# A causal linear-attention loop: value products moved ahead of the loop, sines in three pieces, transposes and masks four tiles at a time

### What does this kernel compute?

```python
def _L0_attn_ref(x, kw1, kb1, kw2, kb2, qw1, qb1, qw2, qb2, vw, vb):
    key_phase = _encode_phase(x, kw1, kb1, kw2, kb2)      # tanh(tanh(x w1 + b1) w2 + b2) * PI
    query_phase = _encode_phase(x, qw1, qb1, qw2, qb2)
    value = jnp.einsum('bld,ed->ble', x, vw) + vb
    v_exp = value[:, :, None, :]
    mem_real = jnp.cumsum(jnp.cos(key_phase)[..., None] * v_exp, axis=1)
    mem_imag = jnp.cumsum(jnp.sin(key_phase)[..., None] * v_exp, axis=1)
    retrieved = jnp.sum(mem_real * jnp.cos(query_phase)[..., None]
                        + mem_imag * jnp.sin(query_phase)[..., None], axis=2)
    norm = jnp.sqrt(jnp.arange(1, L + 1, dtype=x.dtype) * K)[None, :, None]
    return retrieved / norm
...
h = h + _L0_attn_ref(_layernorm(h, axis=-1), ...)
```

### What does the change do?

The two blocks become one. All value products are issued right behind the last tanh layer's products, four tiles into one bank of two, and one VectorE addition per chunk writes them to a buffer for all 33 tiles. Fold and sine run in three pieces of 12, 12 and 9 tiles; the fold of a piece waits for the tanh results of its own chunks. Transposes and key-query products are prepared in chunks of four tiles, each chunk into one bank, ahead of the tile that uses them (two tiles at the first tile of a chunk, one at each of the next two, none at the last); one ScalarE copy and two VectorE mask operations then serve four tiles. In the loop TensorE issues the state's increment ahead of the output of the same tile.

The removed second block is cut here; it stands in full above.

```diff
@@ -327,6 +327,15 @@
             l1_mm, l1_done, l2_mm, l2_done, abs_done, feat_done = (
                 sem(n) for n in ("l1_mm", "l1_done", "l2_mm", "l2_done", "abs_done", "feat_done"))
             own = Chain("phase_vector")
+            val = sb(st, "val", [P, TILES, HALF])
+            keyT = sb(st, "keyT", [P, 2, BANK])
+            att = sb(st, "att", [P, 2, BATCH, BANK])
+            state = sb(st, "state", [P, 2, HALF])
+            v_mm, v_sb, kt_mm, kt_sb, a_mm, a_sb, m_mm, m_sb, o_mm, o_sb, st_zero = (
+                sem(n) for n in ("v_mm", "v_sb", "kt_mm", "kt_sb", "a_mm", "a_sb", "m_mm", "m_sb", "o_mm", "o_sb", "st_zero"))
+            ps_v, ps_kt, ps_a, ps_m, ps_o = ps[0:2], ps[0:2], ps[2:4], (ps[4], ps[7]), (ps[5], ps[6])
+            NC = len(CHUNKS)
+            SPANS = [slice(a * P, b * P) for a, b in PIECES]
             with nc.Block() as block:
                 v3 = lambda a: a[:, :, :].rearrange("p i (b f) -> p (i b) f", b=BATCH)
 
@@ -337,9 +346,49 @@
                         nc.vector.tensor_tensor(v3(cent)[:, g], v3(cent)[:, g], spread(stat[:, 2, g], g, FEAT), ALU.mult)\
                             .then_inc(ln1_done, 1)
                     for k in range(2):
-                        dve.wait_ge(l2_done, 2 * len(CHUNKS))
-                        nc.vector.scalar_tensor_tensor(fold_abs[k], feat[k][:, :], const("phase", 0, P, 0, 1), feat[k][:, :],
-                                                       ALU.mult, ALU.max).then_inc(abs_done, 1)
+                        nc.vector.memset(state[:, k, :], 0.0).then_inc(st_zero, 1)
+
+                    def add_bias(c):
+                        c0, w = CHUNKS[c]
+                        nt = w // P
+                        dve.wait_ge(v_mm, c + 1)
+                        nc.vector.tensor_tensor(val[:, c0 // P:c0 // P + nt, :], ps_v[c % 2][:, 0:w].rearrange("p (i f) -> p i f", f=HALF),
+                                                const("vb").unsqueeze(1).to_broadcast([P, nt, HALF]), ALU.add).then_inc(v_sb, 1)
+
+                    def mask(c):
+                        w = CHUNKS[c][1]
+                        if c >= 2:
+                            dve.wait_ge(o_mm, 4 * (c - 1))
+                        for b in range(BATCH):
+                            dve.wait_ge(a_mm, BATCH * c + b + 1)
+                            nc.vector.tensor_tensor(att[:, c % 2, b, 0:w].rearrange("p (t q) -> p t q", q=P),
+                                                    ps_a[b][:, 0:w].rearrange("p (t q) -> p t q", q=P),
+                                                    const("keep").unsqueeze(1).to_broadcast([P, w // P, P]), ALU.mult).then_inc(a_sb, 1)
+
+                    for p, span in enumerate(SPANS):
+                        dve.wait_ge(l2_done, 2 * min(3 * p + 3, NC))
+                        for k in range(2):
+                            nc.vector.scalar_tensor_tensor(fold_abs[k][:, span], feat[k][:, span], const("phase", 0, P, 0, 1),
+                                                           feat[k][:, span], ALU.mult, ALU.max).then_inc(abs_done, 1)
+                    for c in range(NC):
+                        add_bias(c)
+                    mask(0)
+                    dve.wait_ge(st_zero, 2)
+                    for j in range(TILES):
+                        if j < TILES - 1:
+                            dve.wait_ge(m_mm, j + 1)
+                            if j >= 1:
+                                dve.wait_ge(m_sb, BATCH * j)
+                                dve.wait_ge(o_mm, j)
+                            for b in range(BATCH):
+                                f = slice(b * FEAT, (b + 1) * FEAT)
+                                nc.vector.tensor_tensor(state[f, (j + 1) % 2, f], state[f, j % 2, f], ps_m[j % 2][f, f], ALU.add)\
+                                    .then_inc(m_sb, 1)
+                        dve.wait_ge(o_mm, j + 1)
+                        nc.vector.scalar_tensor_tensor(hid[:, j, :], ps_o[j % 2][:, 0:HALF], const("inv_norm", 0, P, j, j + 1),
+                                                       hid[:, j, :], ALU.mult, ALU.add).then_inc(o_sb, 1)
+                        if j % 4 == 2 and j // 4 + 1 < NC:
+                            mask(j // 4 + 1)
 
                 @block.tensor
                 def _(pe):
@@ -370,6 +419,64 @@
                                 nc.tensor.matmul(ps[4 + n % 4][:, 0:w], const(name), hkq[:, (c - 1) % 2, k, 0:w],
                                                  start=True, stop=True).then_inc(l2_mm, 1)
 
+                    for c, (c0, w) in enumerate(CHUNKS):
+                        if c >= 2:
+                            pe.wait_ge(v_sb, c - 1)
+                        for t in range(w // P):
+                            last = nc.tensor.matmul(ps_v[c % 2][:, t * P:(t + 1) * P], normT[:, c0 + t * P:c0 + (t + 1) * P], const("vw"),
+                                                    start=True, stop=True)
+                        last.then_inc(v_mm, 1)
+
+                    def prepare(i):
+                        c, t = i // 4, i % 4
+                        tokens, columns = slice(i * P, (i + 1) * P), slice(t * P, (t + 1) * P)
+                        ends = t == 3 or i == TILES - 1
+                        if t == 0:
+                            pe.wait_ge(feat_done, 2 * piece_of(c) + 2)
+                            if c == 0:
+                                pe.wait_ge(v_sb, NC)
+                                pe.wait_ge(l2_done, 2 * NC)
+                            else:
+                                pe.wait_ge(a_sb, BATCH * c)
+                            if c >= 2:
+                                pe.wait_ge(kt_sb, c - 1)
+                        kt = nc.tensor.transpose(ps_kt[c % 2][:, columns], feat[0][:, tokens], const("ident"))
+                        if ends:
+                            kt.then_inc(kt_mm, 1)
+                        for b in range(BATCH):
+                            r = slice(b * FEAT, (b + 1) * FEAT)
+                            a = nc.tensor.matmul(ps_a[b][:, columns], feat[0][r, tokens], feat[1][r, tokens], start=True, stop=True)
+                            if ends:
+                                a.then_inc(a_mm, 1)
+
+                    for i in range(4):
+                        prepare(i)
+                    for j in range(TILES):
+                        c, t = j // 4, j % 4
+                        tokens, columns = slice(j * P, (j + 1) * P), slice(t * P, (t + 1) * P)
+                        if j < TILES - 1:
+                            pe.wait_ge(kt_sb, c + 1)
+                            if j >= 2:
+                                pe.wait_ge(m_sb, BATCH * (j - 1))
+                            nc.tensor.matmul(ps_m[j % 2][:, 0:HALF], keyT[:, c % 2, columns], val[:, j, :], start=True,
+                                             stop=True).then_inc(m_mm, 1)
+                        for i in ((4 * c + 4, 4 * c + 5), (4 * c + 6,), (4 * c + 7,), ())[t]:
+                            if i < TILES:
+                                prepare(i)
+                        if j == 0:
+                            pe.wait_ge(st_zero, 2)
+                        else:
+                            pe.wait_ge(m_sb, BATCH * j)
+                        if j >= 2:
+                            pe.wait_ge(o_sb, j - 1)
+                        o = ps_o[j % 2][:, 0:HALF]
+                        nc.tensor.matmul(o, feat[1][:, tokens], state[:, j % 2, :], start=True, stop=False)
+                        pe.wait_ge(a_sb, BATCH * (c + 1))
+                        for b in range(BATCH):
+                            f = slice(b * FEAT, (b + 1) * FEAT)
+                            last = nc.tensor.matmul(o[:, f], att[:, c % 2, b, columns], val[:, j, f], start=False, stop=(b == 1))
+                        last.then_inc(o_mm, 1)
+
                 @block.scalar
                 def _(act):
                     normalise_scalar(act, v3(cent), v3(work), stat, GROUPS, *ln1)
@@ -394,92 +501,17 @@
                                 nc.scalar.activation(feat[k][:, c0:c0 + w], ps[4 + n % 4][:, 0:w], ACT.Tanh, bias=const(name))\
                                     .then_inc(l2_done, 1)
 
-                    for k in range(2):
-                        act.wait_ge(abs_done, k + 1)
-                        nc.scalar.activation(feat[k][:, :], fold_abs[k], ACT.Sin, bias=const("phase", 0, P, 2, 3),
-                                             scale=const("phase", 0, P, 1, 2)).then_inc(feat_done, 1)
-
-
-            val = sb(st, "val", [P, 2, HALF])
-            keyT = sb(st, "keyT", [P, 2, P])
-            att = sb(st, "att", [P, 2, BATCH, P])
-            state = sb(st, "state", [P, 2, HALF])
...
+                    for p, span in enumerate(SPANS):
+                        for k in range(2):
+                            act.wait_ge(abs_done, 2 * p + k + 1)
```

(9 more changed lines are left out.)

### What did one profiled run look like?

One profiled execution on the slowest core, in us unless ns is written; L12 is line 12 of the kernel. 1 busy time (PEld: TensorE's weight loads), 2 busy tenths in 40 slices (PEclk: granted clock), 3 DMA queues, 4 the chain that ended last, 5 costly groups with the idle time before them and its releaser, 6 DMA issues. The chain is left out here.

```text
span 4052.3 us, 67013 instructions
## 1 busy us (share of the span) xinstructions
PE 3567.6 (88%) x23871; PEld 1233.7 (30%) x23871; DVE 3229.9 (80%) x3782; ACT 2797.4 (69%) x5310; POOL 371.8 (9%) x1426
## 2 busy tenths in 40 slices
PE   5496899999999999999999999999999999999813
PEld 1283322233223322232223222322232223322303
DVE  7347689877887789778986898789877987788786
ACT  3404478777777777777877788778877877787611
POOL 5000200010001000110011000100010001000000
PEclk8658799999999999999998999999999999999956
DMA  1103100000000000000000000000000000000001
GB/s 60 24 1 112 40 9 9 5 24 9 9 5 20 13 5 9 18 12 7 9 12 16 9 5 9 23 9 5 5 24 9 9 5 23 9 9 5 13 0 21
DMA packets 54344, 62.69 MB, mean 15 GB/s; under 512 B 21203, under 2 KB 48979, under 8 KB 52163
## 3 DMA queue, kind: packets, MB, share of 16 engines
q1 hardware_dynamic: 53987, 58.10, 4.9%
HBM read 41.67 MB, written 16.40 MB: 14 GB/s over the span
## 5 line engine op out<-in xcount | busy, mean ns | idle before, releaser
L1088 DVE TENSOR_REDUCE pmax<-ps_max 128x1 f32<-128x1024 f32 (+4 forms) x2398 | 2676.3, 1157 | 366.4 <-PE ps_max L1157 317.3
L1039 ACT ACTIVATE prob<-ps_ring 128x512 f32<-128x512 f32 x4488 | 2304.6, 609 | 495.3 <-PE ps_ring L1178 424.6
L1178 PE MATMUL ps_ring<-query,keys 51*128 51x512 f16 x4224 | 1385.4, 387 | 141.9 <-issue 35.3
L1191 PE MATMUL ps_ring<-prob,vhead 128*32 128x512 f32 x8976 | 1260.6, 630 | 0.1
L1157 PE MATMUL ps_max<-keys,query 48*128 48x512 f16 (+3 forms) x4800 | 1167.7, 346 | 6.0
L1178 PEld LDWEIGHTS ps_ring<-query,keys 51*128 51x128 f16 x4224 | 336.8, 94 | 1351.0 <-ACT prob L1039 1067.3
L1157 PEld LDWEIGHTS ps_max<-keys,query 48*128 48x128 f16 x4800 | 323.3, 94 | 215.0 <-DVE pmax L1088 146.7
L1191 PEld LDWEIGHTS ps_ring<-prob,vhead 128*32 128x32 f32 x8976 | 234.5, 111 | 350.4 <-ACT prob L1039 186.6
L1102 DVE TENSOR_REDUCE fsum<-ps_ring 128x68 f32<-128x272 f32 (+3 forms) x264 | 111.7, 423 | 225.5 <-PE ps_ring L1198 225.5
L1051 ACT ACTIVATE osum<-ps_ring 128x512 f32<-128x512 f32 (+3 forms) x264 | 157.5, 597 | 142.5 <-PE ps_ring L1191 141.4
L1043 ACT ACTIVATE query<-ps_ring 3x512 f16<-3x512 f32 x264 | 155.3, 588 | 123.6 <-PE ps_ring L1170 119.7
(11 more groups left out here) (200 smaller groups left out, 2044.1 us busy)
## 6 DMA issues: line engine op xcount, KB each, us to landing
query<-queries_scratch SPq DMA_DIRECT2D x402, 64.0 KB, 2.5
queries_scratch<-part SPq DMA_DIRECT2D x4, 2112.0 KB, 6.6
keys<-keys_scratch SPq DMA_DIRECT2D x36, 128.0 KB
keys<-keys_scratch SPq DMA_DIRECT2D x36, 64.0 KB
keys_scratch<-part SPq DMA_DIRECT2D x1, 2112.0 KB, 6.7
con<-packed_dram SPq DMA_DIRECT2D x1, 2068.0 KB, 9.6
x_sb<-x_dram SPq DMA_DIRECT2D x2, 1024.0 KB, 8.5
tokens_scratch<-acc SPq DMA_DIRECT2D x8, 256.0 KB, 2.0
```

The source lines that it names most:

```text
L1039: nc.scalar.activation(prob[:, n % NP, :], ps_ring[plan.bank_of[step]][:, :], ACT.Exp, scale=float(HD) ** 0.5 / PRODUCT).then_inc(exp_done, 1)
L1088: nc.vector.tensor_reduce(dst, src, AX.X, ALU.max).then_inc(max_read, 1)
L1178: last = nc.tensor.matmul(o, keys[0:KM, j * P:(j + 1) * P], queries_of(i)[0:KM], start=True, stop=(j < i))
L1191: last = nc.tensor.matmul(bank[32 * q:32 * q + 32, :], vhead[:, jj, :], prob[:, nblock[(ii, jj)] % NP, :], start=(jj < 4), stop=(jj + 4 > ii))
```

### How long did it take before?

| | before |
|---|---|
| time, median of 3 runs (us) | 4063.12 (4058.23 to 4066.38) |
| profiled execution, own time / span (us) | 4054.11 / 4052.3 |
| mean granted TensorE clock over the span | 0.92 |
| TensorE matmul busy (us) | 3567.6 |
| VectorE busy (us) | 3229.9 |
| ScalarE busy (us) | 2797.4 |

### Faster or slower?

Faster: a run takes 0.86% less time than it did.

| | before | after |
|---|---|---|
| median (us) | 4062.91 (4058.23 to 4066.38, 4 runs) | 4022.48 (4013.30 to 4038.61, 4 runs) |
| ratio, 95% interval | | 0.9914 (0.9894 to 0.9934) |
| profiled execution, own time / span (us) | 4054.11 / 4052.3 | 4038.61 / 4036.8 |
| mean granted TensorE clock over the span | 0.92 | 0.922 |

By the ratio the kernel is 0.86% faster, about 35 us; the two medians lie 40 us apart. The execution that was profiled is the longest of the four: its span is only 15.5 us shorter than the one before. Both sizes, 15.5 us and 35 us, have to be explained.

What follows compares the result with a forecast made beforehand. The prediction took TensorE at a granted clock of 0.50 to bound the loop. Value products, start and new waiting summed to about 14 + 2 - 2 = 14 us gained, giving 4047 us, range 4025 to 4056.

Steps and rivals of the forecast that it cites:

- what bounds the loop: Linear-attention loop: TensorE bounds it, busy 111.5 of 114 us at clock 0.50; VectorE (51.7 us) and ScalarE (9.5 us) set nothing.
- the value product's price: Loop: the value product leaves each tile's TensorE path, 33 x 0.42 = 13.9 us, moving into TensorE's 13 us idle before it.
- the start: Start of the loop, 191.3 us before: with folds and sines in pieces, between 1 us later and 4 us earlier.
- the ends of the loop: Before the first output: four tiles must be prepared, copied and masked, about 2 us of new waiting.
- The sum: Whole kernel: about 14 + 2 - 2 = 14 us gained, somewhat more if the clock stays up for the first tiles.
- The forecast's main term: Loop: value products taken out of the 33 tiles, 13.9 us gained.
- the rest stays bound by TensorE at the lower clock: Remaining loop work, 33 x 2.95 us: stays at the lower clock, since its mix of short products is nearly the same.
- The upper clock in the loop: Loop: TensorE, no longer idle before it, keeps the upper clock through it; some 50 us would go, one chance in ten.

### Why was the prediction right in direction and short in size?

The main cause of the gain is TensorE's time in the linear-attention loop, in two parts: each tile has less work (2.92 us instead of 3.37 at a granted clock of 0.50), and in some executions (seven of eleven, by their mean clock) part of the loop runs at 1.00, where a tile takes 1.78 us. The first part, with an earlier start and shorter last tiles, moved the loop's end from 304.75 to 282.35 us; the second moved it on to 266.27 us in the one of three traced executions that had it. Some 6 to 7 us are lost again behind the loop, most of them at the lower clock.

- **Right, at the lower clock: what bounds the loop.** The prediction said that TensorE sets the loop and that VectorE and ScalarE set nothing. In the trace of the change at the lower clock TensorE is busy for all of the 20 us from 200 to 220 us, and moving the value products alone, with masks and copies still tile by tile, gave a tile of 2.95 us, within 0.03 us of the whole change. Larger masks and copies bought almost nothing per tile.
- **Right: the value product's price.** 33 x 0.42 = 13.9 us was forecast; the tile fell by 0.45 us, 33 x 0.45 = 14.9 us.
- **Right: the start.** The loop was to start between 1 us later and 4 us earlier; it started 2.6 us earlier (188.96 against 191.60), when the last bias addition ended. This is what the pieces are worth: with whole folds and the value products behind them the loop started at 196.6 us.
- **Mis-sized: the ends of the loop.** About 2 us of new waiting were taken off, because four tiles must be prepared before the first output; it was 1.3 us (6.9 us from the loop's start to the first output, before 5.6 us). Nothing was put down for the last tiles, which have nothing left to prepare: the last five outputs took 8.2 us (273.79 to 282.00) where they took 16.1 us before (288.27 to 304.40), and the smaller tile explains only 5 x 0.45 = 2.3 us of these 7.9 us. This is why the stage gave 22.4 us, 4.9 us more than tile and start together.
- **Missed: behind the loop.** The sum took every microsecond of the stage for one of the span. The rest of the kernel took 3753.3 to 3754.5 us in three traces of the change and 3747 us in two of the kernel before, so an execution with the loop at the lower clock gained 15.5 us (4052.3 to 4036.8). That matches the 14 to 16 us that were forecast only because these two errors nearly cancel, which is luck. The forecast's main term alone shows it best: with nothing but the value products moved, the loop ended 10.1 us earlier and the kernel took 4053.1 us against 4053.8 us (ratio 0.9992, 0.9982 to 1.0002): in its trace, of the longest of ten executions, 15 us more lay behind the loop. What goes with these losses is the granted clock: TensorE had 460 to 461 us at 0.50 behind the loop before, 469 to 470 us in the change and 493 us with the value products alone.
- **Wrong: "the rest stays bound by TensorE at the lower clock".** The upper clock in the loop was priced at 50 us and given one chance in ten, as all or nothing. It is neither. Of eleven executions of the changed kernel four took 4037 to 4043 us, with a mean clock of 0.922 or 0.923 over the span; the other seven took 4010 to 4032 us at 0.924 to 0.932. The trace of one of these seven, at 4021 us, shows the clock rise near 239 us, in the middle of the loop, and 76 or 77 matmul records in 10 us instead of 46. The other six were not traced; that the clock rose in their loops is read from their mean clocks. On that reading the gain was 35 us in one set of runs (ratio 0.9914, three of four executions under 4033 us) and 25 us in another (0.9937, three of six), and the median of 4022 us lies below the forecast range that began at 4025 us, because the sum had the loop at the lower clock.

What shows that the clock sets the loop, and not waits that the change happened to shorten: one added bf16 product of 384 columns in every tile, pure extra work, brought the clock to 1.00 from about 206 us on, the tile to 1.84 us, the loop's end to 255.6 us and the median to 4009.3 us (4002 to 4012), 25 us under the change's median of 4034.7 us on the same chip; everything else in the loop was left as it was. Holding TensorE idle for 10.4 us ahead of the loop started it at 0.50 and put the median at 4049.6 us, 15 us over the change's, yet there too a traced execution took up the upper clock near 240 us. The rival, that executions differ behind the loop, in the turns of the softmax attention (one turn for each of eight heads), falls: the traces at 4021 and 4039 us take 2947.1 and 2947.3 us from the first to the last head.

The Trainium skill, "TensorE: Matmul & The Clock Gate", Part 1, says that half rate is the resting state of the clock and that activity releases it. The kernel before does not fit that simple reading: TensorE was busy for 111.5 of 114 us and the granted clock was 0.50 throughout, in two traces. The measurement decides, and the prediction was right to rely on the row there. What the row could not say was that the clock would turn in some executions once the loop had changed.

What stays open: why the upper clock comes in one execution near 239 us and in another only near 280 us, and why the stages behind the loop, with the same instructions, get more of the lower clock after the change.

### What carries over to other kernels?

Before forecasting a loop that TensorE bounds, read its granted clock: at 0.50 the loop has a second price, here 1.78 us a tile instead of 2.92, and a change to the loop can switch between the two, even in some executions only. Treat that as a part of the sum with a spread, not as all or nothing; and compare the stage's gain with the span's, since here 6 to 7 of 22 us did not arrive, and of the 10 us of the value products alone none did. A cheap product added to the loop tells whether the clock is the lever.

### What did the runs show of the hardware that was not expected?

- The same loop of the same program ran at a granted clock of 0.50 from about 195 to 280 us in one execution, and rose to 1.00 near 239 us in another.
- Adding a product to every tile made the loop shorter: 255.6 us at its end against 266 to 284 us without it.
- Once the clock is 1.00, four tiles take 7.13 us, and TensorE is no longer busy all the time (9.43 of 10 us).
- Of two turns of the softmax attention with the same 2,787 matmul records one takes 423.0 us and the next 420.0 us: the longer one has 31 us at a granted clock of 0.50, the shorter one 24.
